# The order of ScalarE's work in the first attention: the job's result behind the first exponential, the third turn's eviction behind the third

### What does this kernel compute?

```python
def _L0_conv_ref(x, qkv_w, qkv_b, rpb, proj_w, proj_b, g1_w, g1_b, g2_w, g2_b, ln_g, ln_b):
    DIM, K, NH = (128, 7, 8)
    B, H, W, C = x.shape
    hd = C // NH
    q, kk, v = jnp.split(x @ qkv_w + qkv_b, 3, axis=-1)
    ...                                            # q scaled by hd ** -0.5, all into 8 heads of 16
    ih, bh = _nbhd_idx(H, K)
    iw, bw = _nbhd_idx(W, K)
    kn = kk[:, ih][:, :, :, iw].transpose(0, 1, 3, 5, 2, 4, 6)
    vn = v[:, ih][:, :, :, iw].transpose(0, 1, 3, 5, 2, 4, 6)
    attn = jnp.einsum('bijnd,bijnpqd->bijnpq', q, kn) + bias[None]
    a = jax.nn.softmax(attn.reshape(B, H, W, NH, K * K), axis=-1)
    out = jnp.einsum('bijnpq,bijnpqd->bijnd', a.reshape(B, H, W, NH, K, K), vn).reshape(B, H, W, C)
    out = out @ proj_w + proj_b
    gate = jax.nn.sigmoid(jax.nn.relu(x @ g1_w + g1_b) @ g2_w + g2_b)
    y = x + out * gate
    mu = jnp.mean(y, axis=-1, keepdims=True)
    var = jnp.var(y, axis=-1, keepdims=True)
    return (y - mu) / jnp.sqrt(var + 1e-05) * ln_g + ln_b
```

### What does the change do?

ScalarE's list is rewritten in the loop of the first attention. Before, a step s holds: first exponential, first turn's eviction, second exponential, third turn's eviction (where there is a third turn), third exponential, the result of job s - 1, fourth exponential. Now it holds: first exponential, the result of job s - 1, first turn's eviction, second and third exponential, third turn's eviction, fourth exponential. The two jobs in `CEN` keep their place behind the third exponential, and their square now waits for VectorE's copy of the same product (`cenb`) in place of the product (`cen`). The lists of the other engines are the same.

```diff
--- before.py
+++ after.py
@@ -1146,7 +1146,7 @@
                     nc.scalar.activation(gate[:, t, :], ps[:, 7, :], ACT.Exp, scale=-1.0).then_inc(sem("sig"), 1)
                 elif j in CEN:
                     t = CEN[j]
-                    act.wait_ge(sem("cen"), t + 1)
+                    act.wait_ge(sem("cenb"), t + 1)
                     nc.scalar.activation(sqs(0, t), ps[:, 7, :], ACT.Square).then_inc(sem("sq"), 1)
                 elif j in VAR:
                     t = VAR[j]
@@ -1169,15 +1169,16 @@
             for s in range(1, NU + 2):
                 if s < NU:
                     weights0(s, 0)
+                if s > 1 and s - 1 not in CEN:
+                    job0(s - 1)
                 if s <= NU:
                     turned0(s - 1, 0)
                 if s < NU:
                     weights0(s, 1)
+                    weights0(s, 2)
                 if s <= NU and len(BLOCKS[unit(s - 1)[1]]) == 3:
                     turned0(s - 1, 2)
-                if s < NU:
-                    weights0(s, 2)
-                if s > 1:
+                if s - 1 in CEN:
                     job0(s - 1)
                 if s < NU:
                     weights0(s, 3)
```

### What did one profiled run look like?

One profiled execution on the slowest core, in us unless ns is written; L12 is line 12 of the kernel. 1 busy time (PEld: TensorE's weight loads), 2 busy tenths in 40 slices (PEclk: granted clock), 3 DMA queues, 4 the chain that ended last, 5 costly groups with the idle time before them and its releaser, 6 DMA issues.

```text
span 630.4 us, 9426 instructions
## 1 busy us (share of the span) xinstructions
PE 542.9 (86%) x3600; PEld 286.9 (46%) x3600; DVE 389.1 (62%) x706; ACT 355.0 (56%) x678; POOL 75.0 (12%) x67
## 2 busy tenths in 40 slices
PE   6889988898996898889898898988998997677997
PEld 2665655554442333224333333322464483553886
DVE  2455644366388547475977977810555655866986
ACT  3677777775250423666576676748865625305553
POOL 5000000031047900203000000000520000000000
PEclk9999999999997587999999999959999998769999
DMA  8600000000000500053200000001300000000000
GB/s 306 264 3 1 2 2 2 1 2 1 0 1 1 91 11 1 0 91 65 47 1 1 1 1 1 1 2 46 131 1 2 1 1 0 2 0 0 1 33 34
DMA packets 5517, 18.10 MB, mean 29 GB/s; under 512 B 1632, under 2 KB 1760, under 8 KB 5088
## 3 DMA queue, kind: packets, MB, share of 16 engines
q1 hardware_dynamic: 5472, 17.50, 9.6%
HBM read 11.72 MB, written 1.05 MB: 20 GB/s over the span
## 4 chain that ended last, share of the span: by engine, by line
PE 68%; DVE 16%; ACT 13%; issue 2%; DMA 1%; SPq 0%; ACTq 0%; DVEq 0%
PE ps L435 60%; DVE mx L1357 9%; PE ps L587 5%; ACT r_p L1245 3%; ACT r_p L1103 2%; ACT r_p L1095 2%; PE ps L775 1%; ACT r_p L1067 1%; ACT r_p L1069 1%; DVE r_p L1580 1%; DVE r_prt L1574 1%; DVE r_p L1392 1%; DVE r_prt L1584 1%; DVE r_o L1397 1%; ACT r_stk L1085 1%
## 5 line engine op out<-in xcount | busy, mean ns | idle before, releaser
L1245 ACT ACTIVATE r_p<-ps 128x512 f32<-128x512 f32 x256 | 135.2, 617 | 83.7 <-PE ps L435 83.3
L1357 DVE TENSOR_REDUCE mx<-ps 128x2 f32<-128x1024 f32 x128 | 150.5, 1218 | 50.8 <-PE ps L435 50.6
L435 PE MATMUL ps<-stkr 48*128 48x512 f32 (+1 forms) x384 | 96.1, 482 | 17.3 <-DVE mx L1357 11.7
L435 PE MATMUL ps<-r_p,r_v 128*32 128x512 f32 (+3 forms) x832 | 86.0, 508 | 2.1 <-ACT r_p L1245 2.1
L435 PEld LDWEIGHTS ps<-stkr 48*128 48x128 f32 (+1 forms) x384 | 43.2, 198 | 96.3 <-DVE mx L1357 36.8
L1445 DVE CUSTOM_DVE_ANT_0 r_p<-ps,r_tab 128x209 f32<-128x209 f32 (+1 forms) x128 | 44.9, 401 | 32.0 <-PE ps L435 32.0
L1095 ACT ACTIVATE r_p<-r_p,mx 128x209 f32<-128x209 f32 (+1 forms) x128 | 57.8, 483 | 3.0 <-DVE mx L1445 2.9
L1103 ACT ACTIVATE r_p<-ps 95x512 f32<-95x512 f32 (+2 forms) x48 | 28.5, 593 | 33.7 <-PE ps L587 33.7
L587 PE MATMUL ps<-cst,r_p 128*95 128x128 f32 (+2 forms) x320 | 44.8, 280 | 1.8 <-ACT r_p L1095 1.1
L587 PEld LDWEIGHTS ps<-cst,r_p 128*95 128x95 f32 (+2 forms) x320 | 36.3, 150 | 18.5 <-ACT r_p L1095 9.2
L1453 DVE COPY r_p<-ps 95x512 f32<-95x512 f32 (+1 forms) x32 | 22.0, 686 | 24.4 <-PE ps L587 24.4
(11 more groups left out here) (199 smaller groups left out, 799.2 us busy)
## 6 DMA issues: line engine op xcount, KB each, us to landing
r_tab<-in_tab SPq DMA_DIRECT2D x4, 836.0 KB, 13.9
r_tab<-in_w SPq DMA_DIRECT2D x1, 2688.0 KB, 10.4
stkr<-nhi SPq DMA_DIRECT2D x32, 64.0 KB, 2.3
cst<-in_cst SPq DMA_DIRECT2D x1, 1124.5 KB, 18.5
r_tab<-in_tab SPq DMA_DIRECT2D x2, 532.0 KB, 7.4
r_tab<-in_tab SPq DMA_DIRECT2D x1, 1064.0 KB, 10.1
xt<-in_xT SPq DMA_DIRECT2D x4, 256.0 KB, 7.3
stkr<-nlo SPq DMA_DIRECT2D x16, 64.0 KB, 2.3
```

Of the source, the lines that this page charges most:

```text
L435: return nc.tensor.matmul(out, lhsT, rhs, start=start, stop=stop, **kw)
L1245: nc.scalar.activation(pa2[:, u % 12, :], ps[:, l2_bank(u), :], ACT.Exp).then_inc(sem("exp2"), 1)
L1357: v.tensor_reduce(mx[:, o:o + 2], ps[:, bank:bank + 2, :], AXIS.X, ALU.max).then_inc(sem("p1"), 1)
```

### How long did it take before?

| | |
|---|---|
| median of 3 runs | 636.14 us |
| runs | 633.23 to 637.06 us |
| profiled execution | 632.34 us, span 630.4 us |
| mean granted clock of TensorE | 0.926 |
| busy, of the span: TensorE | 542.9 us (86%) |
| VectorE | 389.1 us (62%) |
| ScalarE | 355.0 us (56%) |
| GpSimd | 75.0 us (12%) |
| chain that ended last, by engine | TensorE 68%, VectorE 16%, ScalarE 13% |

### What was expected?

TensorE bounds the kernel, with 16.2 us of first-attention waits caused by ScalarE's order, not its load. Waits and restarts 15.6, less 1.1, plus 1.35 of clock: 15.9 off 632.34, then 3.8 to the median: 620 us (614 to 627).

### Faster or slower?

Change in run time: -2.9%.

The changed kernel takes **618.5 us** (median of four timed runs, 612.6 to 621.8) against 636.6 us for the kernel before (633.2 to 640.2): a ratio of 0.9705, 95% interval 0.9614 to 0.9795. The forecast was 620 (614 to 627), faster by over 1%.

The account below looks back on a forecast made before the run.

Parts of the forecast that it names:

- The total: Whole kernel: 15.9 us off the profiled 632.34 gives 616.4; 3.8 more for the median gives 620.
- The early job result: First attention: job result ahead of the first turn's eviction; 21 TensorE waits go, 14.1 us, 15.6 with restarts.
- The third turn's eviction: First attention, three-turn steps: moved behind the third exponential, it still leaves 0.46 us to spare before TensorE's next step.
- The gate job: One first-attention step: third turn starts 1.12 us late, against 1.05 lost before; nothing won, nothing lost.
- Jobs with two instructions: First attention, jobs 20, 22, 26 and 29 (Ln, then Exp): pair priced at 1.34 us, together 1.1 us lost.
- The centring jobs: First attention, jobs 27 and 30: square's wait for VectorE's copy is covered, costing nothing; 1.5 us at most if late.
- The clock in the attention: First attention, 105 to 110 us: the fall of the granted clock should not recur, gaining up to 1.35 us.
- What follows the attention ... moves up as a whole: After the first attention: everything there only depends on it, so all of it should start earlier, with no loss.
- Rival 1: First attention: scores wait for VectorE's reductions, 0.35 us in each of 21 steps, 7.4 lost: 627; chance 0.10.
- Rival 2: Second attention: slow-clock time grows by half, costing up to 11 us: 631; chance 0.07.
- Rival 3: First attention: job's product reaches ScalarE late and holds its queue, some 10.7 us slower: 647; chance 0.03.

Follow-up runs that it names:

- late gate pair: Changed kernel with only the gate's job (Exp and Ln) back behind the third exponential, ahead of the third turn's eviction: 617.66 us, ratio 0.9724.
- kernel with two copies: Changed kernel with two added ScalarE copies of bank 7 into unused space ahead of each of 17 job results: 626.38 us, ratio 0.9831.
- two kernels with early centring jobs: Changed kernel with the centring jobs also at the step's head: 615.54 us; the same with the gate's job behind the third exponential: 615.03 us.
- that of 981.6 us: Changed kernel measured once more, no edit: 618.46 us, ratio 0.972; its profiled execution was unusually long, for an open reason.

### Why was the prediction right, step by step?

**The total.** The attention came out by the parts of the sum, but that the median (618.5) lies so near 620 is in part luck. For the profiled execution the sum gave 616.4, and it took 618.88, because of the 2.0 and 1.3 us outside the attention. The 3.8 us from the profiled execution to the median did not carry over: the median before now lies 4.3 above its profiled execution, the one after 0.4 below. The two errors cancel for the most part.

**The early job result.** Right in mechanism and size. The 21 waits are gone, steps of 4.93 became 3.95, steps of 3.53 became about 3.1, and the last first turn starts at 134.56, forecast "near 134". The first turn's eviction slipped and the third turn did not wait, as costed. The experiments show that this move alone gives nearly all (110.55 against 109.66), which the prediction did not try to divide.

**The third turn's eviction.** Right that it costs nothing. It also gains little here; by itself it would have shortened the stretch to about 119.5 (an estimate without the low clock; 123.85 as measured).

**The gate job.** As forecast, nothing won, nothing lost (5.16 to 5.10), by the exchange that was named:

```profile
88.80 1.04 PE L587 MATMUL ps<-cst,r_p 128*95 128x128 f32 x8
...
89.00 0.75 DVE L1467 TENSOR_SCALAR x<-ps,vec 128x512 f32<-128x512 f32 x1 [0.17 <-PE ps L435]
...
89.78 0.63 ACT L1134 ACTIVATE x<-x 128x512 f32<-128x512 f32 x1 [0.76 <-DVE x L1467]
...
90.45 0.72 ACT L1136 ACTIVATE x<-x,ones 128x512 f32<-128x512 f32 x1
...
91.08 0.57 ACT L1103 ACTIVATE r_p<-ps 95x512 f32<-95x512 f32 x1
...
91.71 0.63 PE L587 MATMUL ps<-cst,r_p 128*76 128x128 f32 x4 [1.08 <-ACT r_p L1103]
```

ScalarE stands 0.76 for VectorE with the first turn's eviction queued behind it, and the third turn waits 1.08 for that eviction (forecast: 1.12 late). The wait before was 1.05. The Trainium skill's strict order of ScalarE's queue ("PSUM — Partial Sum Buffer", "Engine vs sequencer instructions"), weighed in the prediction, agrees with this row: 1.08 us is its price where the job's result is late, and nothing where it is early. The late gate pair (step 4.25) shows that the job's place and not its work costs this.

**Jobs with two instructions.** Mis-sized: 1.1 us forecast, about 0.3 of waiting measured. One of the two three-turn steps:

```profile
94.09 0.60 ACT L1140 ACTIVATE r_stk<-ps 128x512 f32<-128x512 f32 x1
...
94.72 0.63 ACT L1142 ACTIVATE r_stk<-r_stk 128x512 f32<-128x512 f32 x1
...
95.26 0.57 ACT L1103 ACTIVATE r_p<-ps 95x512 f32<-95x512 f32 x1
...
95.89 0.63 PE L587 MATMUL ps<-cst,r_p 128*76 128x128 f32 x4 [0.16 <-ACT r_p L1103]
```

From the start of the first instruction to the start of the eviction are 1.17 us; I had taken 1.34, the sum of the gate pair's two durations. Most of the difference is that this pair is shorter (0.60 + 0.63 = 1.23); the rest is that the eviction starts 0.09 before the second instruction has ended, while that one, which needs the first one's result, starts 0.03 behind it. The third turn waited 0.16 and 0.17 where 0.37 was forecast. The two-turn steps lost nothing instead of 0.2 each: their exponentials overlap too (four in a row took 1.54), and on 209 keys one takes 0.46, where the sum had the 0.51 of 266 keys.

**The centring jobs.** Right: steps of 4.38 and 3.67 as before, and the 1.0 of L1150 still in the list. VectorE's copy delayed nothing.

**The clock in the attention.** Right that the fall would go, a little too small in price: the sum counted the fall to 110 us, and it went on to 110.7. It does not come right behind the gate step's wait, as the prediction has it; the wait next ahead of it is that for job 20's result, in the kernel before:

```profile
105.97 1.09 PE L435 MATMUL ps<-x,ones 1*128 1x512 f32 x2 [1.00 <-ACT r_stk L1140]
...
106.99 1.79 PE L587 MATMUL ps<-cst,r_p 128*95 128x128 f32 x8
```

```profile
107.30:110.70 3.40, 3.40 (x35) 2.62 (x34) 0.69 (x1) 1.48 (x4) 0.54 (x1) 0.50 0.02 5
```

Take the steps alone. The step at the fall is 6.56 long before and would be about 4.95, so the fall cost 1.6 in that trace and the order is worth 126.49 - 1.6 - 109.66 = **15.2** (forecast 14.5). In the second trace of the kernel before the falls cost 133.53 - 124.9 = 8.6, and in the kernel with the third turn's move alone about 4.3. All three traces that keep the late job result have a fall between 105 and 135 us; none of the eight with early job results whose clock can be read has one inside the stretch. That the waits bring the falls is not shown by this: the changed kernel keeps a wait of 1.08 in its gate step, the kernel with two copies has twelve waits of up to 1.1 us (5.9 in all), and neither has a fall there. The timed difference of 18 us is larger than the profiled pair's 13.5. Falls of different size could make up that difference, since the profiled execution before (632.34) was below its median, but the timed runs of the kernel before have no trace that would show it.

**What the sum left out.** "What follows the attention ... moves up as a whole" failed by a little, at least in this trace. L1150's wait stayed at the end of the attention, and right behind it the clock now fell:

```profile
132.81 0.58 ACT L1150 ACTIVATE r_v<-ps 128x512 f32<-128x512 f32 x1
...
133.54 1.09 PE L435 MATMUL ps<-x,ones 1*128 1x512 f32 x2 [0.96 <-ACT r_v L1150]
...
134.56 1.92 PE L587 MATMUL ps<-cst,r_p 128*95 128x128 f32 x8
...
141.76 6.97 PE L435 MATMUL ps<-pad,r_v 128*128 128x512 f32 x12 [0.99 <-DVE pad L1398]
```

The third row is a first turn that takes 1.04 elsewhere. From it to the first product of the next part (the fourth row) are 7.20 us; before, the same two stand at 149.35 and 155.28, 5.93 apart. The difference, 1.27, is nearly all of the +1.3. The kernel before has the same wait for L1150, and there the clock fell later, at 155.1, in the next part. The second trace of the changed kernel has no fall at this place (it comes at 139.8), and its part behind the attention takes 481.2, as before. Over the traces that part takes 479.5 to 484.2, so 1.3 us of it in one trace is within what comes and goes. The two kernels with early centring jobs have no L1150 wait, and their clock is 1.00 here (early centring jobs alone; the changed kernel has 0.84 from 128 to 150):

```profile
128.00:150.00 22.00, 19.56 (x125) 9.42 (x124) 12.61 (x24) 8.84 (x19) 1.97 (x5) 1.00 0.00 1
...
176.00:210.00 34.00, 28.81 (x73) 11.26 (x74) 24.61 (x25) 9.55 (x15) 26.42 (x15) 0.50 0.26 47
```

But further on, in the second row, they stay at the lower level for 34 us in one piece, where the changed kernel has pieces of 6.8 and 23.9, and over the whole span their time at 1.2 GHz is no shorter (88.8 and 85.3 us in these two, 88.5 and 81.4 in two traces of the changed kernel). What sets the place and the size of these later falls stays open, and with it why 1.84 us less of attention is not seen clearly in the timed runs.

The start, +2.0, was not foreseen either. The instructions there are the same, and T of step 2 lies between 22.86 and 25.30 over all traces but that of 981.6 us. The first matmul waited 0.75 longer for its load (5.63 us against 4.88), and it and the seven behind it then took 6.75 us against 5.46, which is the other 1.3. There are only two traces of the kernel before, at 22.86 and 23.70, so that the change has no part in this is argued from unchanged code and not shown.

**The rivals.** Rival 1 (scores waiting for VectorE) did not occur: no such group is in TensorE's list. Rival 2 did not occur where it was put: the second attention's clock stayed at 0.79; 1.3 us of its kind came at the attention's end, in one trace. Rival 3's mechanism is real, and the copies show from where it costs: one extra instruction is nearly free, two are not.

### What carries over to other kernels?

An engine that is idle a quarter of the time can still pace the kernel by its order: in a queue that works strictly in turn, put first the result that frees a buffer another engine is about to need, and behind it the work that has spare time, after checking from the rows that the moved instruction's own input is there when the queue comes to it (here T + 0.20; the gate step shows what it costs where it is not). Two edits that shorten the same wait are not worth the sum of what each is worth alone: 5.4 and 14.3 us alone against 15.2 together, all three without the clock. And a pair of back-to-back instructions is priced from start to start, in rows of that very pair, and not by the durations of another.

### What was not expected of the hardware?

The granted clock of the same program differs from execution to execution: the kernel before lost 1.6 us to it inside the attention in one trace and 8.6 in another, with the same list of instructions and nearly the same waits. The wait next ahead of the fall was 1.0 us long in both, and ahead of the second trace's further fall 1.1. The Trainium skill ("TensorE: Matmul & The Clock Gate", section "What's actually happening") says that the monitor does not restart with the kernel; the two traces agree with that as far as they go. With the waits closed no trace had a fall in the attention, which may be why the timed runs gained more than the steps' 15.2 us; the runs do not show it. At the attention's end, where the wait for L1150 was closed too, the low clock came later and over the whole span was no less.
